# Decoder layer on one core: the attention body laid out anew, with five batches in work

## Chip, core and metric

One NeuronCore of a Trainium2 chip runs the whole program. The metric is the device time of one execution in microseconds (us), lower is better.

## What is computed

One decoder layer over 64 batches of 256 tokens with 256 features, 16 heads of 16 features, a context of 77 rows with 192 features per batch, and a gated feed-forward part with quantised weights and activations. The change touches only the two attention parts:

```python
# linear attention
q, k = relu(q), relu(k)
z = 1.0 / (einsum('bhnd,bhd->bhn', q, k.sum(2) + EPS) + EPS)
kv = einsum('bhnd,bhnc->bhdc', k, v)
x = x + (einsum('bhnd,bhdc->bhnc', q, kv) * z) @ Wout + bout   # q, k, v from layernorm(x) @ Wqkv
# cross attention
scores = einsum('bhid,bhjd->bhij', q2, k2) * hd ** -0.5        # q2 from layernorm(x) @ Wq
x = x + (softmax(scores) @ v2) @ Wo                            # k2, v2 from the context
# then x + down(q(q(gate * sigmoid(gate)) * up)) of layernorm(x), each q a fake quantisation
```

## The kernel before

The program has an attention stage (attention_phase) and four feed-forward stages that start when the normalised result of all 64 batches is known. The attention stage takes one batch at a time through five engines. Each engine has its own `body(b, par, h)`, a hand-written order of its steps for a few neighbouring batches, and `bodies` runs that body for b = -1, 0, 1, a loop over pairs, and 62, 63, 64. Order between engines comes from semaphores alone: `p_...` is raised by TensorE, `v_...` by VectorE, `a_...` by ScalarE, `g_...` by GpSimd, and each counts batches.

The steps of a batch, with the engine and the line of each:

- First norm: statistics (DVE, L469, L476), inverse deviation (POOL, L347, L350), normalise (DVE, L483), transpose of xn1 (PE, L846), its high half as float16 (ACT, L733) and its low half (DVE, L561).
- Queries (PE, L910), keys and values (PE, L954), their evacuation (ACT, L756, L775, L776), the sums over tokens (PE, L973), masked by head (DVE, `kvbd`, L613, L614), numerator and denominator (PE, L983), the quotient `otok` (DVE, L630 to L638), its transpose, halves and projection (PE L846, ACT L792, DVE L561, PE L899), and the first residual x1 (DVE, L663).
- Context: transposed context (PE, L944; ACT, L767, L769), context keys (PE, L883; DVE `kTm`, L625), seven small products that spread them by head (POOL, L360 to L369), context values (PE, L1011; DVE L658, ACT L746).
- Second norm of x1 into xn2, second queries q2T (PE, L910; ACT, L762; DVE, L591), coarse scores in two halves (PE, L854), their row maxima (DVE, L571), the transposed maxima (PE, L997; ACT, L785), the shifted scores (PE, `shifted_rest` L863, L864 and `shifted_pairs` L873, L877), exponentials (ACT, L738), the weighted values (PE, L1024, L1030), the quotient `o2` (DVE, L684, L687), its transpose, halves and projection, the second residual x2 (DVE, L583).
- Third norm of x2 into xn3, its transpose, its copy (ACT) and the store (SP).

Body b works on b-1 (third norm), b (cross attention), b+1 (linear attention) and b+2 (first norm). PSUM has eight banks (`ps`). The coarse and shifted scores of b hold banks 4 to 7, `shifted_rest` bank 3; banks 0 to 3 serve everything else by turns. TensorE's order in body b is: queries b+1, transpose xn2 of b, projection of b-1, second queries of b, context transpose and keys and values of b+1, coarse scores 0, transpose xn3, sums, coarse scores 1, numerator, context keys, maxima, shifted scores, transpose otok, context values, projection of b+1, weighted values of b, transpose xn1 of b+2, transpose o2 of b. The last bodies also carry the preparation of the feed-forward weights (L532 to L549, L840).

Of the kernel before, what the change touches and what calls it, by code (L numbers as in the profile page):

```python
# [28 lines left out]
P = 128  # L29
# [66 lines left out]
def attention_phase(nc, ps, wh, wl, wscale, xmax, ident, xf, ld_xf, st_x2, st_xn, x2_d, xn_d, x, ctx, mask, wqkv, wout, bout,  # L96
# [9 lines left out]
    with stack:  # L106
# [124 lines left out]
        g_k = sem("g_k")  # L231
# [15 lines left out]
        def bodies(eng, body):  # L247


            body(-1, 1, -1)  # L250
            body(0, 0, 0)
            body(1, 1, 0)
            with eng.Fori(1, NB // 2 - 1) as i:
                body(i * 2, 0, i)
                body(i * 2 + 1, 1, i)
            body(NB - 2, 0, NB // 2 - 1)
            body(NB - 1, 1, NB // 2 - 1)
            body(NB, 0, NB // 2)
# [19 lines left out]
        def there(b):  # L278

            return not isinstance(b, int) or 0 <= b < NB  # L280

        @block.sync
        def _(sp):
# [33 lines left out]
            def body(b, par, h):  # L317
                if there(b + 2) and not (isinstance(b, int) and b < 0):
                    load_x(b + 2, par)
                if there(b - 1):  # L320
                    sp.wait_ge(v_x2, b)
                    sp.dma_start(x2_d[b - 1], x2[1 - par][:].rearrange("p t d -> p (t d)")).then_inc(st_x2[1 - par], 16)
                    store_xn(b - 1, 1 - par)
                if there(b + 2) and not (isinstance(b, int) and b < 0):
                    load_ctx(b + 2, par)
# [10 lines left out]
        def _(gp):  # L336
# [20 lines left out]
            def keys(b, par):  # L357
# [3 lines left out]
                gp.wait_ge(g_k, 2 * b + 1)  # L361
                pool.tensor_tensor(kl[:], kTm[:], kh[:], ALU.subtract).then_inc(g_k, 1)
                half = A2[:, None, :, None]
                pool.tensor_tensor(KS[par][:], kh[:, :, None, :].broadcast_to([P, 2, 2, JP]), half.broadcast_to([P, 2, 2, JP]), ALU.mult)
                gp.wait_ge(g_k, 2 * b + 2)
                for part, k in enumerate((kh, kl)):
                    pool.tensor_tensor(K1[par][part][:], k[:, :, None, 0:JA].broadcast_to([P, 2, 2, JA]),
                                       half.broadcast_to([P, 2, 2, JA]), ALU.mult)
                    last = pool.tensor_tensor(K2[par][part][:], k[:, :, None, JA:JP].broadcast_to([P, 2, HG, JB]),  # L369
                                              HM[:, None, :, None].broadcast_to([P, 2, HG, JB]), ALU.mult)  # L370
# [58 lines left out]
            def body(b, par, h):  # L429
                if there(b - 1):  # L430
                    ln_scale(2, b - 1)
                    gp.wait_ge(v_xn[2], b)
                if there(b + 1):
                    add_bias(b + 1, 1 - par, nth(h, par, 1))
                    ones_columns(b + 1, 1 - par)
                    keys(b + 1, 1 - par)
                if there(b + 2):
                    ln_scale(0, b + 2)
# [3 lines left out]
                if there(b + 1):  # L442
                    ln_scale(1, b + 1)

# [3 lines left out]
        def _(dve):  # L448
# [104 lines left out]
            for half in range(2):  # L553
                dve.wait_ge(a_wa, half + 1)
                cut = slice(half * WA // 2, (half + 1) * WA // 2)
# [17 lines left out]

            def body(b, par, h):
                s, t_ = there(b + 1), there(b)
                if t_:
                    dve.wait_ge(a_xn[1], b + 1)
                    low(3, xn2T, NUP, v_xl[1])
                if there(b - 1):

                    dve.wait_ge(p_out, b)
                    dve.wait_ge(st_x2[1 - par], 16 * nth(h, par, -1))
                    vec.scalar_tensor_tensor(out=x2[1 - par][:], in0=ps[:, 4, :].rearrange("p (t d) -> p t d", t=NT),  # L583
                                             scalar=1.0 / (WUP * VUP), in1=x1[1 - par][:], op0=ALU.mult, op1=ALU.add).then_inc(v_x2, 1)
# [3 lines left out]
                if t_:  # L588
                    dve.wait_ge(a_q2, b + 1)
                    ge(dve, p_s, 2 * b)  # L590
                    vec.scalar_tensor_tensor(out=q2T[1][:].rearrange("p k n -> p (k n)"), in0=ps[:, 5, :],  # L591
                                             scalar=QSCALE, in1=q2T[0][:].rearrange("p k n -> p (k n)"),
                                             op0=ALU.mult, op1=ALU.subtract).then_inc(v_q2l, 1)
                if only(b, NB - 1):
                    dve.wait_ge(p_smx, 1)
                    vec.tensor_reduce(smt[:], ps[0:3, 0, 0:P], AX.X, ALU.max).then_inc(v_smx, 1)
                if only(b, NB):
                    low_weights(1)
                if there(b - 1):
                    normalise(2, b - 1, x2[1 - par], xn3)  # L600
                if only(b, -1):
                    block_scales(0)
                    block_scales(1)
                if t_:
                    maxima(b, 0)
                if s:

                    dve.wait_ge(p_agg, b + 2)
                    ge(dve, p_num, b + 1)
                    a = ps[:, 1, 0:2 * (P + 1)].rearrange("p (g c) -> p g c", g=2)  # L610
                    if only(b, -1):
                        dve.wait_ge(g_c, 10)
                    vec.tensor_tensor(kvbd[:, :, 0:P], a[:, :, 0:P], BM[:, None, :].broadcast_to([P, 2, P]), ALU.mult)  # L613
                    vec.scalar_tensor_tensor(out=kvbd[:, :, P:NG], in0=a[:, :, P:P + 1].broadcast_to([P, 2, HG]),  # L614
                                             scalar=ATT_EPS, in1=HM[:, None, :].broadcast_to([P, 2, HG]),
                                             op0=ALU.add, op1=ALU.mult).then_inc(v_bd, 1)
                if t_:
                    maxima(b, 1)
# [3 lines left out]
                if s:  # L622
                    dve.wait_ge(p_kT, b + 2)
                    ge(dve, g_kbd, b + 1)
                    vec.tensor_scalar(kTm[:].rearrange("p g k -> p (g k)"), ps[:, 1, 0:2 * JP], VUP, column(ANY, b + 1),  # L625
                                      ALU.mult, ALU.mult).then_inc(v_kT, 1)
                if s:
                    dve.wait_ge(p_num, b + 2)
                    ge(dve, v_o, b + 1)
                    vec.tensor_scalar(dz[:].rearrange("p t (g h) -> p t g h", g=2),  # L630
                                      ps[:, 0:3:2, 0:2 * NG].rearrange("p t (g c) -> p t g c", g=2)[:, :, :, P:NG],
                                      ATT_EPS, None, ALU.add).then_inc(v_dz, 1)
                    dve.wait_ge(v_dz, b + 2)
                    vec.reciprocal(zz[:], dz[:]).then_inc(v_z, 1)
                    dve.wait_ge(v_z, b + 2)
                    ge(dve, p_oT, b + 1)
                    for t in range(NT):
                        last = vec.tensor_tensor(  # L638
                            otok[:, t, :].rearrange("p (g h i) -> p g h i", g=2, h=HG),
                            ps[:, 2 * t, 0:2 * NG].rearrange("p (g c) -> p g c", g=2)[:, :, 0:P].rearrange("p g (h i) -> p g h i", h=HG),  # L640
                            zz[:, t, :].rearrange("p (g h) -> p g h", g=2)[:, :, :, None].broadcast_to([P, 2, HG, HD]), ALU.mult)
                    last.then_inc(v_o, 1)
                if there(b + 2):
                    dve.wait_ge(ld_x[par], 16 * nth(h, par, 2))
                    stats(0, b + 2, xin[par])
                if there(b + 2):
                    aggregate(0, b + 2)
                late = 2 if only(b, 0) else 1 if only(b, 1) else 0 if only(b, NB - 2) else None
                if s:
                    if late is not None:  # L650
                        spread_levels(late)
                    dve.wait_ge(a_oT, b + 2)
                    low(1, oT, VUP, v_oTl)

                    if late is not None:
                        round_levels(late)
                    dve.wait_ge(p_v, b + 2)
                    vec.scalar_tensor_tensor(out=V2[1 - par][:, :, 0:HD], in0=ps[:, 2, D:2 * D].rearrange("p (h i) -> p h i", h=H),  # L658
                                             scalar=column(VALID2, b + 1), in1=HM16[:, :, None].broadcast_to([P, H, HD]),
# [1121 lines left out]
```

## Time and profile before

| | |
|---|---|
| median of 3 runs | 2694.32 us (2693.64 to 2694.54) |
| profiled execution | 2691.15 us, span 2689.4 us |
| TensorE busy | 2531.5 us, 94% of the span |
| weight loads | 1794.1 us, 67% |
| VectorE, ScalarE, GpSimd busy | 2032.4 (76%), 1252.4 (47%), 808.3 us (30%) |
| mean granted TensorE clock | 0.982 |

The attention stage takes the first 1650 us or so of the span. Matmuls are pipelined: a matmul's row is longer than the time after which the next one starts. So the cost of a piece of TensorE work is read here from start to start of the rows, and a row's "idle before" is only that part of a gap in which nothing was still draining. Groups in a timeline are merged: "x8" is eight instructions.

### The profile page before, as it was taken

The page shows a single profiled execution, that of the slowest core. Times are in us where ns is not written, and L with a number is a line of the kernel's source. Part 1 is how long each engine was busy: PE and PEld are TensorE (multiplying, and loading weights), DVE is VectorE, ACT ScalarE, POOL GpSimd, SP SyncE. Part 2 cuts the span into 40 slices and gives each one's busy share as a digit, 9 for nine tenths or more (in the row PEclk, how much of TensorE's full clock was granted, in tenths as well). Part 3 has the DMA queues.
Part 4 walks back from the last instruction along what each step waited for, and adds up shares of the span by engine and source line. Part 5 has one row for each costly group of instructions (what it writes and reads, how often), then busy time and mean ns, then how long its engine had stood idle before and what let it go on. Part 6 is the DMA issues. An engine that isn't in the chain of part 4 may idle for free. (4 is left out here: it accounts for less than half of the span.)

```text
span 2689.4 us, 58457 instructions
## 1 busy us (share of the span) xinstructions
PE 2531.5 (94%) x19514; PEld 1794.1 (67%) x19514; DVE 2032.4 (76%) x3601; ACT 1252.4 (47%) x1934; POOL 808.3 (30%) x1339
## 2 busy tenths in 40 slices
PE   4999999999999999999999988999999999998999
PEld 3777777777777777777777764444444434447888
DVE  4776677767776777677767766888899999997665
ACT  2343434343434343434343434777688854443333
POOL 2443334333333333333333331222255520000000
PEclk9999999999999999999999997999999999999999
DMA  3011011101110111011101103777689889899997
GB/s 91 26 38 38 29 34 38 38 29 34 38 38 29 34 38 38 29 34 38 38 29 34 38 22 135 266 266 266 222 289 290 287 283 322 303 306 350 331 335 256
DMA packets 169865, 361.39 MB, mean 134 GB/s; under 512 B 22315, under 2 KB 62827, under 8 KB 169835
## 3 DMA queue, kind: packets, MB, share of 16 engines
q1 hardware_dynamic: 144139, 290.75, 32.8%
q10 hardware_dynamic: 25696, 70.27, 6.6%
q8 instruction: 16, 0.26, 0.0%
q14 instruction: 14, 0.11, 0.0%
HBM read 184.79 MB, written 176.16 MB: 134 GB/s over the span
## 5 line engine op out<-in xcount | busy, mean ns | idle before, releaser
L1677 PE MATMUL ps<-R,wh 128*128 (+1 forms) x2304 | 697.6, 381 | 7.3 <-DVE R L1370 4.2
L1677 PE MATMUL ps<-R,wl 128*128 (+1 forms) x1152 | 438.4, 381 | 0.0
L1677 PEld LDWEIGHTS ps<-R,wh 128*128 128x128 f16 x2304 | 226.0, 98 | 300.7 <-issue 20.8
L1752 PE MATMUL ps<-wh,R 128*128 128x256 f16 x1536 | 253.0, 273 | 3.7 <-DVE R L1532 3.7
L1030 PEld LDWEIGHTS ps<-V,expT 128*128 128x128 f32 x2048 | 252.1, 193 | 0.4 <-ACT expT L738 0.4
L1030 PE MATMUL ps<-V,expT 128*128 128x34 f32 x2048 | 252.2, 268 | 0.1
L347 POOL TENSOR_TENSOR ve<-mv,epst 128x2 f32<-128x2 f32 x192 | 43.9, 229 | 652.3 <-DVE mv L476 652.3
L571 DVE TENSOR_REDUCE mtile<-ps 128x16 bf16<-128x1280 f32 x128 | 190.2, 1486 | 49.2 <-PE ps L854 49.2
L738 ACT ACTIVATE expT<-ps 128x512 f32<-128x512 f32 x320 | 176.9, 601 | 100.2 <-PE ps L864 73.9
L1752 PE MATMUL ps<-wl,R 128*128 128x256 f16 x768 | 210.0, 273 | 0.0
L1677 PEld LDWEIGHTS ps<-R,wl 128*128 128x128 f16 x1152 | 113.1, 98 | 129.5 <-issue 1.7
L1624 ACT ACTIVATE uq<-ps,sc 128x1024 int16<-128x1024 f32 x96 | 106.9, 1114 | 140.9 <-PE ps L1677 134.1
L733 ACT ACTIVATE xn1T<-ps 128x512 f16<-128x512 f32 x64 | 38.2, 597 | 283.9 <-PE ps L846 283.8
L1639 ACT ACTIVATE R<-R 128x1024 f16<-128x1024 int16 x96 | 94.4, 1046 | 154.6 <-PE ps L1752 142.2
L1752 PEld LDWEIGHTS ps<-wh,R 128*128 128x128 f16 x1536 | 150.8, 98 | 21.5 <-DVE R L1532 3.7
L954 PE MATMUL ps<-wah,xn1T 128*128 128x512 f16 x512 | 142.4, 380 | 0.0
L350 POOL TENSOR_TENSOR rstd<-ve,mhalf 128x2 f32<-128x2 f32 x192 | 137.0, 714 | 17.4 <-POOL ve L347 4.8
L1376 DVE TENSOR_REDUCE gtop<-gs 128x1024 f32 x96 | 117.1, 1220 | 30.6 <-ACT gs L1560 30.5
L846 PE MATMUL ps<-ident,xn 128*128 128x128 f32 x768 | 125.2, 286 | 15.0 <-DVE o2T L561 7.5
L483 DVE TENSOR_SCALAR xn<-x,mv,rstd 128x256 f32<-128x256 f32 x256 | 95.0, 413 | 56.0 <-POOL rstd L350 56.0
L1485 DVE TENSOR_TENSOR gs<-xf,uq 128x1024 f32<-128x1024 int16 x96 | 117.4, 1224 | 17.9 <-ACT uq L1624 15.9
L561 DVE SCALAR_TENSOR_TENSOR xn2T<-ps,xn2T 128x512 f16<-128x512 f32 x64 | 44.3, 692 | 103.0 <-ACT xn2T L733 103.0
(232 smaller groups left out, 5712.5 us busy)
## 6 DMA issues: line engine op xcount, KB each, us to landing
gate_scratch<-gs ACTq DMA_DIRECT2D x96, 512.0 KB, 3.0
product_scratch<-gs SPq DMA_DIRECT2D x96, 512.0 KB, 4.1
R<-product_scratch SPq DMA_DIRECT2D x96, 512.0 KB, 6.5
gf<-gate_scratch SPq DMA_DIRECT2D x48, 512.0 KB, 4.6
gs<-gate_scratch SPq DMA_DIRECT2D x48, 512.0 KB, 4.7
level_scratch<-gz SPq DMA_DIRECT2D x96, 256.0 KB, 3.1
xf<-level_scratch SPq DMA_DIRECT2D x96, 256.0 KB, 3.4
xin<-in_x SPq DMA_DIRECT2D x64, 256.0 KB, 2.6
```

What stands on the lines that cost most here:

```text
L350: pool.tensor_tensor(rstd[i][:], ve[i][:], mhalf[:], ALU.pow).then_inc(g_rs[i], 1)
L483: last = vec.tensor_scalar(dst[:, t, :], src[:, t, :], mv[i][:, t, 0:1], rstd[i][:, t:t + 1], ALU.subtract, ALU.mult)
L571: vec.tensor_reduce(mtile[:, t, :].rearrange("p (j r) -> p j r", j=NPAIR)[:, :, 0:4], ps[:, 4:8, 0:4 * JP].rearrange("p j (r k) -> p j r k ...
L738: sc.activation(expT[:, c, :, :], ps[:, 3 + c, :].rearrange("p (g n) -> p g n", g=2), ACT.Exp, scale=1.0 / (VUP * VUP)).then_inc(a_e, 1)
L846: last = te.transpose(ps[:, bank, k * N + t * P:k * N + (t + 1) * P], src[:, t, k * P:(k + 1) * P], ident[:])
L954: last = te.matmul(ps[:, 2 * t, :], xn1T[i][:, k, t * P:(t + 1) * P], (wah, wal)[j][:, k * 3 * D + D:(k + 1) * 3 * D], start=(i == 0 and j ...
L1030: last = te.matmul(ps[:, 4 + t, c0:c0 + 2 * (HD + 1)], expT[:, 1 + j, g, t * P:(t + 1) * P], V1[par][:, g * NPAIR + j].rearrange("p a i -> ...
L1376: vec.tensor_reduce(at(gtop, n * NP + j), gs[j][:], AX.XY, ALU.max)
L1485: vec.tensor_tensor(gs[j][:].rearrange("p a c -> p (a c)"), zl[j], uq[j][:], ALU.mult).then_inc(v_p, 1)
L1624: nc.scalar.activation(uq[j][:].rearrange("p (a c) -> p a c", a=2), pair(j), ACT.Copy, scale=sc[:, KU:KU + 1]).then_inc(a_f, 1)
L1677: last = te.matmul(o, lhs[:, w, col:col + P], tokens(n, k, part), start=(k == 0 and q == 0), stop=(k == KC - 1 and q == 2))
L1752: last = te.matmul(o, lhs[par][:, c0:c0 + P], rhs[:, 2, w0:w0 + D], start=(k == 0 and q == 0), stop=(k == FT - 1 and q == 2))
```

## The change

All steps and their instructions stay the same; where and when they run changes.

- One more batch is in work. Body b now covers b-1 to b+3: statistics of b+3, the keys, values, sums, masked sums and context transpose of b+2, queries to first residual of b+1 together with its second norm and its second queries, cross attention of b with its projection and second residual, third norm of b-1. `bodies` runs -2 to 1, a loop over 2 to 59, and 60 to 64.
- Banks: xn2 is transposed into bank 6, o2 into bank 7, second queries go to bank 4, the second projection to bank 5 (all banks of the scores, between the weighted values and the next coarse scores). xn1 uses bank 3, queries and sums bank 2, numerator and keys and values banks 0 and 1, xn3 bank 0, first projection bank 1.
- TensorE, `shifted_pairs` comes before `shifted_rest`, with the otok transpose between them; ScalarE takes the exponentials in the order 1, 2, 0, 3, 4.
- GpSimd: `keys` is cut in two. `score_keys` (L360, L364) runs as soon as the keys are there, `exact_keys` (L362, L367, L369) waits for the third normalise; `add_bias` (L355) waits for the first normalise.
- SP: the loads are for b+3 and stand between the stores of x2 and xn3.
- VectorE's order in body b: maxima 0, normalise b+2, maxima 1, context keys b+1, quotient otok b+1, statistics x2 of b-1, low half of oT, normalise b-1, first residual b+1, V2, low xn1T b+2, normalise b+1, quotient o2 of b, statistics b+3, low xn2T b+1, xmax, low o2T, low q2T b+1, second residual b, masked sums b+2.
- The steps on the feed-forward weights are placed in other bodies (60 to 64) and use banks 0 to 2, with a wait for the copy of xn3.

TensorE's new body, cut to its order:

```diff
+                    pe.wait_ge(v_q2l, b + 1)
+                    pe.wait_ge(g_ks, b + 1)
+                    ge(pe, v_x2, b)
+                    scores(b, par, 0)
...
+                    pe.wait_ge(v_bd, b + 2)
+                    queries(2, 0, xn1T, v_xl[0], b + 2, p_q)
...
+                    context_keys(0)
+                    pe.wait_ge(v_max, 2 * b + 1)
+                    scores(b, par, 1)
...
+                    context_keys(1).then_inc(p_kT, 1)
+                    pe.wait_ge(a_q, b + 2)
...
+                    last.then_inc(p_num, 1)
+                    context_values(0)
...
                     pe.wait_ge(v_max, 2 * b + 2)
-                    ge(pe, a_xn[2], b)
+                    pe.wait_ge(v_kT, upto(b + 2))
...
+                    context_values(1).then_inc(p_v, 1)
                 if t_:
                     pe.wait_ge(a_m, b + 1)
-                    shifted_rest(b, par)
+                    pe.wait_ge(g_kbd, b + 1)
                     shifted_pairs(b, par)
                 if s:
                     pe.wait_ge(v_o, b + 2)
-                    pe.wait_ge(v_kT, b + 2)
-                    transpose_tiles(1, otok, p_oT)
...
+                    transpose_tiles(0, otok, p_oT)
+                if t_:
+                    shifted_rest(b, par)
                 if s:
                     pe.wait_ge(a_oT, b + 2)
-                    project(0, oT, 3, v_oTl, b + 2, p_att)
+                    project(1, oT, 3, v_oTl, b + 2, p_att)
...
+                    transpose_tiles(3, xn1, p_xn[0])
...
+                    transpose_tiles(0, xn3, p_xn[2])
...
+                    weighted_values(b, par)
...
+                    keys_and_values(1)
+                if s:
+                    pe.wait_ge(v_xn[1], b + 2)
+                    transpose_tiles(6, xn2, p_xn[1])
...
                 if t_:
                     pe.wait_ge(v_o2, b + 1)
-                    transpose_tiles(3, o2, p_o2T)
+                    transpose_tiles(7, o2, p_o2T)
+                if there(b + 2):
+                    ge(pe, v_oTl, b + 2)
+                    ge(pe, a_xn[2], b)
+                    keys_and_values(0)
+                if s:
+                    pe.wait_ge(a_xn[1], b + 2)
+                    queries(4, 4, xn2T, v_xl[1], b + 2, p_q2)
+                if t_:
+                    pe.wait_ge(a_o2T, b + 1)
+                    project(5, o2T, 5, v_o2Tl, b + 1, p_out)
...
+                    last.then_inc(p_agg, 1)
...
+                    last.then_inc(p_cT, 1)
```

And GpSimd's:

```diff
             def add_bias(b, par, use):
                 gp.wait_ge(ld_x[par], 16 * use)
+                gp.wait_ge(v_xn[0], upto(b + 2))
...
+            def exact_keys(b, par):
+                if there(b - 2):
+                    gp.wait_ge(v_xn[2], b - 1)
                 pool.tensor_tensor(kl[:], kTm[:], kh[:], ALU.subtract).then_inc(g_k, 1)
```

## Rows read from the trace of the kernel before

**Rows 1.** Tile q2T, VectorE: min/median/max ns, first and last start.

```profile
L591 DVE SCALAR_TENSOR_TENSOR q2T<-ps,q2T x64: 691/692/693, 59.1 to 1609.7; 128x512 f16<-128x512 f32 x64
```

**Rows 2.** Timeline of TensorE: start, us, instructions, idle before and its releaser.

```profile
800.15 0.32 PE L854 MATMUL ps<-KS,q2T 32*128 32x160 f16 x8
...
810.40 0.40 PE L1024 MATMUL ps<-V,expT 128*128 128x136 f32 x2
...
814.82 0.63 PE L846 MATMUL ps<-ident,xn 128*128 128x128 f32 x4
816.16 0.66 PE L846 MATMUL ps<-ident,o 128*128 128x128 f32 x4 [0.71 <-DVE o L687]
816.66 0.38 PE L910 MATMUL ps<-xn1T,wah 128*128 128x256 f16 x2
...
818.33 0.63 PE L846 MATMUL ps<-ident,xn 128*128 128x128 f32 x4 [0.20 <-DVE o2T L561]
818.79 0.38 PE L899 MATMUL ps<-wah,o2T 128*128 128x256 f16 x2
...
821.41 0.57 PE L944 MATMUL ps<-pick,ctxin 77*128 77x80 f32 x4
821.82 0.60 PE L954 MATMUL ps<-wah,xn1T 128*128 128x512 f16 x2
...
824.51 0.32 PE L854 MATMUL ps<-KS,q2T 32*128 32x160 f16 x8
824.75 0.66 PE L846 MATMUL ps<-ident,xn 128*128 128x128 f32 x4
...
826.43 0.32 PE L854 MATMUL ps<-KS,q2T 32*128 32x160 f16 x8
827.08 1.19 PE L983 MATMUL ps<-kvbd,qT 128*128 128x136 f32 x8 [0.34 <-DVE kvbd L614]
828.11 0.57 PE L883 MATMUL ps<-ctxT,wk 128*128 128x80 f32 x4
828.51 0.28 PE L997 MATMUL ps<-identb,mtile 128*128 128x128 bf16 x2
...
830.25 0.51 PE L873 MATMUL ps<-q2T,K 32*128 32x256 f16 x12
...
831.72 1.89 PE L1011 MATMUL ps<-wv,ctxT 128*128 128x256 f32 x8
```

**Rows 3.** Waits of weight loads, 60 to 1600 us: total us, times, longest.

```profile
PEld ps L846 <- DVE o L687: 60.6, 62, 1.9
PEld ps L863 <- ACT mrow L785: 10.3, 63, 0.2
```

**Rows 4.** Windows: us, busy us (instructions) by engine, granted clock, DMA share, GB/s.

```profile
824.90:850.50 25.60, 24.54 (x215) 19.94 (x215) 17.11 (x41) 9.67 (x22) 9.01 (x20) 0.93 0.10 33
```

**Rows 5.** Timeline of VectorE, same batches.

```profile
815.02 0.36 DVE L684 RECIPROCAL rden<-ps 128x32 f32<-128x32 f32 x1 [0.65 <-PE ps L1030]
...
824.88 1.49 DVE L571 TENSOR_REDUCE mtile<-ps 128x16 bf16<-128x1280 f32 x1 [0.83 <-PE ps L854]
826.52 0.42 DVE L613 TENSOR_TENSOR kvbd<-ps,BM 128x256 f32<-128x256 f32 x1
```

**Rows 6.** Line L483, normalise: min/median/max ns.

```profile
L483 DVE TENSOR_SCALAR xn<-x,mv,rstd x256: 392/409/1346, 50.4 to 1638.3; 128x256 f32<-128x256 f32 x128
```

**Rows 7.** Timeline of ScalarE near the start.

```profile
47.38 4.34 ACT L721 ACTIVATE hidden<-msk 77x4960 bf16<-77x4960 uint8 x1
```

**Rows 8.** Timeline of TensorE at the end of the attention stage.

```profile
1583.33 0.32 PE L854 MATMUL ps<-KS,q2T 32*128 32x160 f16 x8
...
1610.69 0.32 PE L854 MATMUL ps<-KS,q2T 32*128 32x160 f16 x8
...
1649.80 0.61 PE L1677 MATMUL ps<-R,wh 128*128 128x512 f16 x1 [4.22 <-DVE R L1370]
```

**Rows 9.** Line L367, GpSimd's spread keys: min/median/max ns.

```profile
L367 POOL TENSOR_TENSOR K<-kh,A x64: 610/614/2128, 44.0 to 1590.2; 128x256 f16<-128x256 f16 x64
```

More of the change, by code:

```diff
@@ L429, in body @@
             def body(b, par, h):
[L430 to L438, printed above, removed]
+                if there(b + 2) and not only(b, -2):
                     if only(b, 0):
@@ L576, in body @@
                 if t_:
-                    dve.wait_ge(a_xn[1], b + 1)
-                    low(3, xn2T, NUP, v_xl[1])
+                    maxima(b, 0)
+                if only(b, NB - 1):
+                    dve.wait_ge(p_smx, 1)
+                    vec.tensor_reduce(smt[:], ps[0:3, 2, 0:P], AX.X, ALU.max).then_inc(v_smx, 1)
+                if there(b + 2) and not only(b, -2):
+                    normalise(0, b + 2, xin[par], xn1)
+                if t_:
+                    maxima(b, 1)
+                if s:
+                    masked_keys(b + 1)
+                    linear_attention(b + 1)
+                if only(b, 0):
+                    spread_levels(2)
+                if only(b, 1):
+                    round_levels(2)
+                if only(b, NB - 4):
+                    spread_levels(1)
+                if only(b, NB - 3):
+                    round_levels(1)
+                if only(b, NB - 2):
+                    spread_levels(0)
                 if there(b - 1):
[L581 to L584, printed above, removed]
                     dve.wait_ge(v_x2, b)
@@ L587, in body @@
                     aggregate(2, b - 1)
[L588 to L596, printed above, removed]
@@ L599, in body @@
                 if there(b - 1):
                     normalise(2, b - 1, x2[1 - par], xn3)
+                if only(b, NB - 1):
+                    for w in range(3):
+                        scale_levels(w)
+                if s:
+                    first_residual(b + 1, 1 - par)
+                    small_values(b + 1, 1 - par)
+                    aggregate(1, b + 1)
+                if there(b + 2) and not only(b, -2):
+                    dve.wait_ge(a_xn[0], b + 3)
+                    low(3, xn1T, NUP, v_xl[0])
@@ L601, in body @@
+                if s:
+                    normalise(1, b + 1, x1[1 - par], xn2)
                 if only(b, -1):
-                    block_scales(0)
-                    block_scales(1)
+                    block_scales(2)
                 if t_:
-                    maxima(b, 0)
-                if s:
[L608 to L616, printed above, removed]
@@ L778, in body @@
+                if there(b + 2) and not only(b, -2):
+                    copy_xn(0, b + 2, 3, xn1T[0], NUP)
                 if only(b, NB):
@@ L976, in body @@
[L976 to L978 removed]
+                if only(b, NB - 1):
+                    te.transpose(ps[0:3, 2, 0:P], sm[:], ident[:]).then_inc(p_smx, 1)
                 if s:
                     pe.wait_ge(v_bd, b + 2)
[L981 to L985 removed]
```

449 lines of the change are left out of this document (229 added, 220 removed).

## The prediction

> **What bounds the kernel now.** The change touches the attention stage alone, so I first asked for its pace, then for what holds TensorE, then for the others. The tile q2T gives the pace: VectorE's low half of the second queries, once per batch, starts first at 59.1 and last at 1609.7 us [rows 1]. That is 1550.6 us for 63 steps, 24.61 us each. TensorE's timeline gives one undisturbed step: the first coarse scores of two neighbouring batches start at 800.15 and 824.51, 24.36 us apart [rows 2]. TensorE is the busiest engine, so the reader should look for the stretches in that step in which it does nothing useful. A row's idle is only part of such a gap, so I take start to start, less the work between.
>
> - Before the transposes of o2 (816.16): the xn1 transposes started at 814.82, and four such transposes take 0.50 (816.16 to 816.66). 1.34 - 0.50 = 0.84 us idle, waiting for the quotient o2 [rows 2, 3].
> - Before the xn2 transposes (818.33): queries started at 816.66 and take 1.31 (a projection and second queries together take 818.79 to 821.41, 2.62). Idle 0.36.
> - Before the numerator (827.08): coarse scores 1 started at 826.43 and take 0.24 (824.51 to 824.75). Idle 0.41, for the masked sums kvbd.
> - Before the shifted scores: the wait for mrow, 10.3 us in 63 times [rows 3], 0.16 in the weight load's own row and some 0.24 start to start.
>
> Together 1.85 us of 24.36 are waits and 22.51 us is work. VectorE is busy 17.11 us of a step and ScalarE 9.67, GpSimd 9.01 [rows 4], so VectorE has over 5 us of room in a step of 22.5. The bound is thus TensorE's work plus handoffs that its order doesn't cover. The rest of 24.61 is disturbance: the step 824.90 to 850.50 took 25.60 at a granted clock of 0.93 [rows 4], 1.24 more than its neighbour. The engine ran part of it at the lower of its two levels, 1.2 GHz, right after the idle time ahead of the o2 transposes. And the last full step (1583.33 to 1610.69, 27.36 us [rows 8]) is long as there is no batch left to fill its waits.
>
> **What the change removes.** No matmul, evacuation or product is added, so the 22.51 us stay. What moves is what stands between producer and consumer. I walk the new order with these durations, time 0 being the start of coarse scores 0 of batch b.
>
> Masked sums to queries: before, from the end of the token sums (826.43) the masked sums needed until 827.08, 0.65 us, VectorE starting at 826.52 [rows 2, 5]. The new order puts the context transpose (821.41 to 821.82, 0.41) and coarse scores 0 (0.24) there: 0.65 of cover for 0.65. Cost 0 to 0.1; I take 0.02, as the two are that close. Queries run 0.26 to 1.57.
>
> Maxima 0 to coarse scores 1: VectorE starts 0.37 after the coarse scores do (824.51, 824.88) and takes 1.49 [rows 5], so PE may go on at some 1.92. Between stand queries and half the context keys (828.11 to 828.51, 0.40): PE arrives at 1.97. Cost 0, slack 0.05.
>
> Maxima 1 to the transposed maxima: VectorE does maxima 0 (to 1.86), normalise b+2 (two of 0.41 [rows 6], pipelined, about 0.7), maxima 1 (to about 4.0), and the context keys kTm, for which PE now also waits (about 4.3, 0.3 to 0.4 for so small a tile). PE has coarse scores 1, keys, numerator (827.08 to 828.11, 1.03), and half the context values (row of 1.89 for all eight, so about 0.9): it arrives at 4.5. Cost 0, slack 0.2. The other half of the values (0.9) now covers mrow, which stalled PE 0.24 before: cost 0, it removes the 0.24.
>
> The quotient otok: shifted_pairs (830.25 to 831.72 holds it and an otok transpose of 0.49, so 0.98) ends at 6.5, the quotient at about 5.6. Cost 0. The oT halves: otok transposed at 7.0; ScalarE has one exponential first and ends oT at 7.8; VectorE's low half takes 0.69 (the same form as in rows 1), to 8.5. PE does shifted_rest (0.98) to 7.96, then the part of the projection that needs the high half only (a third, 0.44), to 8.40, and waits until 8.56. Cost 0.16. Bounds 0 (before, this projection did not wait in that step) and 0.5.
>
> The quotient o2: it took 1.34 us from the end of the weighted values (814.82) to PE's transposes (816.16) before. Now half of the keys and values (821.82 to 824.51 is both, so 1.35) and the xn2 transposes (0.49) stand there, 1.84. The 0.84 goes, slack 0.5. The halves of xn2 and o2 have half the keys and values and the second queries over them (1.35 and 1.31), so the 0.36 goes too.
>
> The seam: PE now waits for v_x2 ahead of coarse scores 0. From the second projection's end the sums (826.43 less 824.75 less a transpose: 1.1 to 1.2) and the context transpose (0.41) run, 1.5 us; VectorE needs some 0.2 to hear, 0.69 to do it, and may still be in the low half of q2T. Slack 0.5. What is queued behind it on VectorE is the masked sums, counted above.
>
> GpSimd: add_bias and exact_keys now wait for VectorE's normalise steps. Behind exact_keys stands the scale of the second norm, and behind that VectorE's normalise b+1 and, in order, the quotient o2. Third normalise ends at about 9.2, the keys' five products take 2.8, the scale 1.0, normalise ends at about 13.8. The weighted values (810.40 to 814.82, 4.42) end at about 14.8, so o2 is not held up, slack about 1.2. SP: loads for b+3 wait for add_bias of b+1, which is early in the body, and the data is due at 16; hidden.
>
> Sum for a step: 22.51 + 0.02 + 0.16 = 22.69. Four edges lie within 0.2 us of zero slack, and my handoffs are read from one step; I add 0.1 and take 22.8. The short stretches at the low clock stood behind TensorE's idle time, which goes; I count none.
>
> The Trainium skill, in "TensorE: Matmul & The Clock Gate", Part 1, says that the slow state is the default and that activity releases it. By that rule a step with 0.2 us of waits keeps the high clock, which is what the sum has; had I kept the disturbances, it would be 10 us more.
>
> **Start, end and sum.** 62 steps of 22.8 are 1413.6. The step of batch 62 has no keys and values, sums, context and xn1 to do: 22.69 - 2.69 - 1.15 - 0.41 - 0.49 = 17.95, and it loses some 3 to waits that nothing covers, 21.2. VectorE's work on the feed-forward weights in bodies 0, 1, 60 and 61 stands ahead of the low half of oT, whose slack it uses up: some 2.5 in all. 1437.3 us in place of 1550.6: 113 less. The start: the extra body does keys and values of batch 0 first, but VectorE's and ScalarE's other work there stays, such as the 4.34 us of the mask [rows 7], now ahead of keys and values of batch 1; by my walk q2T of batch 0 comes 2 us earlier, bounds 5 earlier and 3 later. The end: from coarse scores 0 of batch 63 to the first feed-forward matmul 39.1 us before (1610.69 to 1649.80 [rows 8]); the chain x2, xn3, last weights is the same, with a wait for the copy of xn3 (0.6) and fewer uncovered steps. I take 39, bounds 35 and 42. Behind it nothing changes.
>
> Saving 113 + 2 = 115. On the profiled execution's own 2691.15 that is 2576; the median of the runs is 3.2 higher, so 2579 us. Ends from the bounds: a step of 22.5 (no wait, no allowance) is 19 less; with 4 at the ends, 2556.
>
> **Rivals.** (1) Handoffs cost more. Edges without slack add up when VectorE is late at the seam, where it has a dense run (low half of q2T, residual, masked sums, maxima 0, normalise, maxima 1, keys, quotient) of over 7 us. With 0.3 more at two of them a step is 23.4: 62 x 0.6 = 37 more, 2616. For: slack of 0.02 to 0.2. Against: VectorE has 5 us free in a step, so lateness doesn't grow.
>
> (2) GpSimd's spread keys run beside VectorE and block each other. One of them took 2128 ns at most where the median is 614 [rows 9], 1.5 more. Should two of the four stretch so (3.0), the quotient o2 starts 1.8 late, of which 0.5 is slack: 1.3 a step, 81 in all, 2660. Against: the median shows that beside residual, statistics and low halves nothing stretches, and those are its neighbours again.
>
> (3) Slower than before: the same mechanism with all four at 2128 ns, 6.1 us. Then o2 starts 4.9 late, PE stalls 4.4 in each step, which is 27.2, and the kernel takes 2579 + 62 x 4.4 = 2852. It decides from the point where the keys stretch by 1.2 + 0.5 + 1.8 = 3.5 us.
>
> The normalise step shows the same, 1346 ns at most against 409 [rows 6]. The Trainium skill, in "SBUF — State Buffer", SBUF: two separate sides, has a rule for it that speaks against moving GpSimd's work: an exclusive port pair, held for a whole instruction, the other engine blocked. The maxima in the two rows agree; by it the sum stays if normalise never meets the keys, which the two new waits see to, and becomes (2) or (3) otherwise.
>
> (4) The lower clock comes once in every step after all, as in 824.90 to 850.50: 1.24 x 62 = 77 more, 2656. Against: most steps before had 1.85 us of waits and kept the higher level.
>
> (5) The change does not take the waits out, only moves them: TensorE waits 1.85 us elsewhere, within 0.2% of before. It would need an edge with over 1.5 us missing; I found none.
>
> **How the numbers follow.** Forecast 0.68; (1) 0.16; (2) 0.04; (3) 0.05; (4) 0.04; (5) 0.03. The range runs from 2556 to 2622, which takes in the bounds and (1): 0.82 or so. A difference under 0.2% (5 us) can't be told from none. Faster are the forecast, (1), (2), (4): 0.92; the same 0.02 and slower 0.06, from (3) and (5).
>
> **What would show it.** Tile q2T's starts 1428 to 1440 us apart from first to last; in a step no wait for o2, kvbd, mrow, one of about 0.2 for the low half of oT; PE's granted clock 1.00 nearly throughout; maximum of L367's row as now. Wrong would be a step over 23.1 us, a wait ahead of coarse scores 0 or 1, or spread keys above 0.7 us.

## The result, and the profile after

| | before | after |
|---|---|---|
| median | 2694.28 us (2693.64 to 2694.54, 4 runs) | 2555.51 us (2553.69 to 2556.19, 4 runs) |
| profiled execution | 2691.15 us, span 2689.4 | 2555.39 us, span 2553.6 |
| mean granted TensorE clock | 0.982 | 0.991 |

The ratio is 0.9484, 95% interval 0.9468 to 0.9501: 139 us saved. I had forecast 2579 us with a range of 2556 to 2622, so the kernel is 23.5 us faster than forecast and just below the range.

The pace, as in [rows 1]: tile q2T, VectorE, with min/median/max ns and the first and last start.

```profile
L734 DVE SCALAR_TENSOR_TENSOR q2T<-ps,q2T x64: 691/692/693, 56.4 to 1474.4; 128x512 f16<-128x512 f32 x64
```

The starts are 1418.0 us apart, 22.51 for each of 63 steps, where there were 1550.6 and 24.61. The matching stretches, as in [rows 4, 8], are one step in the loop, the step of batch 62, and the time from there to the first feed-forward matmul (us, busy us by engine PE, PEld, DVE, ACT, POOL, granted clock, DMA share, GB/s):

```profile
800.43:822.95 22.52, 22.41 (x217) 18.84 (x217) 16.42 (x42) 9.50 (x21) 9.14 (x19) 1.00 0.12 38
1453.63:1475.90 22.27, 20.28 (x187) 16.76 (x187) 15.81 (x34) 7.83 (x16) 7.58 (x13) 0.92 0.07 26
1475.90:1511.21 35.31, 20.50 (x163) 16.13 (x163) 27.01 (x52) 11.97 (x20) 3.12 (x4) 0.81 0.18 60
```

TensorE is busy 22.41 of 22.52 us. What is left of its waits stands in its timeline (start, us, instructions), the counterpart of [rows 2]:

```profile
800.43 0.32 PE L901 MATMUL ps<-KS,q2T 32*128 32x160 f16 x8
800.70 0.39 PE L964 MATMUL ps<-xn1T,wah 128*128 128x256 f16 x2
...
805.22 1.08 PE L937 MATMUL ps<-wv,ctxT 128*128 128x256 f32 x4
806.23 0.51 PE L920 MATMUL ps<-q2T,K 32*128 32x256 f16 x12
...
807.71 0.49 PE L910 MATMUL ps<-q2T,K 128*128 128x256 f16 x3
...
808.58 0.38 PE L953 MATMUL ps<-wah,oT 128*128 128x256 f16 x2
808.80 0.38 PE L953 MATMUL ps<-wal,oT 128*128 128x256 f16 x2
809.29 0.61 PE L953 MATMUL ps<-wah,oT 128*128 128x256 f16 x4
...
817.20 0.60 PE L893 MATMUL ps<-ident,o 128*128 128x128 f32 x4
817.63 0.59 PE L972 MATMUL ps<-wah,xn1T 128*128 128x512 f16 x2
...
821.55 1.06 PE L1093 MATMUL ps<-vtok,ktok 128*128 128x129 f32 x8
822.44 0.57 PE L1099 MATMUL ps<-pick,ctxin 77*128 77x80 f32 x4
```

Two matmuls of a projection elsewhere take 0.22 us from start to start; here 808.80 to 809.29 is 0.49. So this one place holds 0.27 us. The waits of weight loads, 60 to 1550 us, name the same place in all 63 steps (total us, times, longest; 0.40 us each, since a weight load can start ahead of its matmul), and the wait for o that headed [rows 3] is down to 1.1 us in two steps:

```profile
PEld ps L953 <- DVE oT L578: 25.0, 63, 0.7
```

The ends of the span, compared with before: the first q2T starts 2.7 us earlier (56.4, was 59.1), the loop is 132.6 shorter, coarse scores 0 of batch 63 stand 0.5 later behind the last q2T, the end of the stage is 3.8 shorter (35.3, was 39.1), and the feed-forward part is 2.8 longer (1511.21 to the end of the span, 1042.4; before 1039.6). That adds up to the 135.8 between the spans. In the eleven kernels below that last part takes 1041.1 to 1045.8; I put its few us down to no step.

### The profile page after: what moved, and what is told of

Its sections match the earlier page's. It is cut to its first block and busy times, and to the rows that moved or that the text cites. A ratio compares the mean times of both kernels' runs of the same rounds, so it can differ in the third digit from the quotient of the medians.

```text
span 2553.6 us, 58227 instructions
## 1 busy us (share of the span) xinstructions
PE 2470.8 (97%) x19514; PEld 1777.7 (70%) x19514; DVE 1985.8 (78%) x3601; ACT 1232.9 (48%) x1934; POOL 803.0 (31%) x1339
## 5 line engine op out<-in xcount | busy, mean ns | idle before, releaser
L780 ACT ACTIVATE expT<-ps 128x512 f32<-128x512 f32 x320 | 170.3, 608 | 99.5 <-PE ps L924 99.0
L355 POOL TENSOR_TENSOR ve<-mv,epst 128x2 f32<-128x2 f32 x192 | 38.4, 200 | 483.9 <-DVE mv L493 483.9
L805 ACT ACTIVATE ktok<-ps 128x256 f32<-128x256 f32 x128 | 49.2, 384 | 273.4 <-PE ps L972 273.4
L972 PE MATMUL ps<-wah,xn1T 128*128 128x512 f16 x512 | 153.5, 382 | 21.2 <-DVE xn1T L578 21.2
L364 POOL TENSOR_TENSOR xb<-xin,bias 128x512 f32<-128x512 f32 x64 | 81.3, 1271 | 211.3 <-DVE xn L500 196.5
L937 PE MATMUL ps<-wv,ctxT 128*128 128x256 f32 x512 | 131.5, 386 | 0.0
```

Source lines behind the costliest of these rows:

```text
L780: sc.activation(expT[:, c, :, :], ps[:, 3 + c, :].rearrange("p (g n) -> p g n", g=2), ACT.Exp, scale=1.0 / (VUP * VUP)).then_inc(a_e, 1)
L937: last = te.matmul(ps[:, 2, part * D:(part + 1) * D], ctxT[:, k, part * P:(part + 1) * P], wv2[:, k, :], start=(k == 0), stop=(k == 1))
L972: last = te.matmul(ps[:, t, :], xn1T[i][:, k, t * P:(t + 1) * P], (wah, wal)[j][:, k * 3 * D + D:(k + 1) * 3 * D], start=(i == 0 and j == ...
```

## Experiments

Unless said otherwise an experiment starts from the changed kernel. Kernels run together share their runs of the kernel before, whose medians were 2693.64 to 2694.55. A time given without a range is that of a single run. Steps are counted as in [rows 1], by the starts of q2T.

**The wait for oT.** If the 0.27 us is a handoff that the new order doesn't cover, an order that starts it earlier must take it out.

```diff
                     context_values(1).then_inc(p_v, 1)
+                if s:
+                    pe.wait_ge(v_o, b + 2)
+                    transpose_tiles(0, otok, p_oT)
                 if t_:
...
                     shifted_pairs(b, par)
-                if s:
-                    pe.wait_ge(v_o, b + 2)
-                    transpose_tiles(0, otok, p_oT)
```

On ScalarE the copy of oT moves ahead of all exponentials.

> The changed kernel with the quotient otok transposed ahead of shifted_pairs, and ScalarE's oT ahead of all exponentials. One step now holds one wait, 0.27 us for the low half of oT. Theory A (TensorE's order sets the time, the wait is lack of cover): 0.98 us more cover, the wait goes, 62 x 0.27 = 17 us less, step 22.25 us. Rival B (the wait only moves): the exponentials start some 0.5 us later and the weighted values wait for them, step stays at 22.5 us.

2537.04 us (2534.39 to 2538.13, 4 runs), ratio to the kernel before 0.9415 (0.9399 to 0.9431). The tile q2T of this kernel:

```profile
L734 DVE SCALAR_TENSOR_TENSOR q2T<-ps,q2T x64: 691/692/693, 57.3 to 1454.2; 128x512 f16<-128x512 f32 x64
```

That is 22.17 us a step and 0.34 less, where the wait held 0.27. TensorE's timeline of this kernel shows the projection without its gap:

```profile
817.61 1.08 PE L936 MATMUL ps<-wv,ctxT 128*128 128x256 f32 x4
818.53 0.60 PE L892 MATMUL ps<-ident,otok 128*128 128x128 f32 x4
819.06 0.51 PE L919 MATMUL ps<-q2T,K 32*128 32x256 f16 x12
...
820.93 0.38 PE L952 MATMUL ps<-wah,oT 128*128 128x256 f16 x2
...
822.24 1.04 PE L892 MATMUL ps<-ident,xn 128*128 128x128 f32 x8
```

The projection takes 1.31 (it was 808.58 to 810.17, 1.59). The second half of the context values takes 0.92 ahead of transposes, where it took 1.01 (805.22 to 806.23) ahead of the shifted pairs with their tiles of 32 rows; the transposes take 0.04 more there (818.53 to 819.06, 0.53). So the wait gave back 0.28 and the new neighbours 0.05: what stands next to what changes a piece's cost by up to 0.1 us.

The other way to give the copy more time is to bring back the order of the kernel before for the shifted scores: rest first, pairs behind the otok transposes, exponentials 0 to 4.

```diff
-                    shifted_pairs(b, par)
+                    shifted_rest(b, par)
...
-                    shifted_rest(b, par)
+                    shifted_pairs(b, par)
```

> The changed kernel with shifted_rest ahead of shifted_pairs again, exponentials in the order 0 to 4, the weighted values waiting for the first three. Between the otok transposes and the projection stands the longer of the two pieces, 0.99 in place of 0.87 us, so the wait of 0.27 should fall to 0.15: 22.4 us a step, 7 us less. If the order mattered for the exponentials, the weighted values wait and it is slower.

2544.2 us, q2T 57.8 to 1461.3, 22.28 a step: 11 us gained where 7 were expected. TensorE's timeline of this kernel, and the waits of its weight loads:

```profile
803.04 0.38 PE L953 MATMUL ps<-wal,oT 128*128 128x256 f16 x2
803.37 0.61 PE L953 MATMUL ps<-wah,oT 128*128 128x256 f16 x4
```

```profile
PEld ps L953 <- DVE oT L578: 14.8, 62, 0.7
PEld ps L953 <- ACT oT L824: 13.1, 62, 0.2
```

The weight loads now wait for both halves of oT, but only the one for the low half shows in the matmuls: 0.33 us from start to start in place of 0.22, a gap of 0.11 where there were 0.27. The second half of the context values, ahead of full tiles again, takes 0.92 in place of 1.01, and the otok transposes 0.53 in place of 0.49. That adds up to 0.21 of the 0.23 us that the step lost. So the swap of the two kinds of shifted scores, which the change made, costs it time by itself.

**Is the work really 22.25?** The new step less its wait is 22.25 us, where I had counted 22.51 of work for the same instructions. Two causes were to be told apart: fp32 transposes cost less or more according to their neighbours (a change of type), or before there was another stop that I had read as work. Three runs put the same four transposes of a constant in different places: among float16 matmuls, among fp32 transposes, and behind the coarse scores.

```diff
                     queries(4, 4, xn2T, v_xl[1], b + 2, p_q2)
+                if s and t_:
+                    for q in range(4):
+                        te.transpose(ps[:, 6, q * P:(q + 1) * P], ident[:], ident[:])
```

> The changed kernel with four more transposes (of the identity, into bank 6, read by nobody) between the second queries and the second projection, both float16. Theory L (a transpose costs 0.109 us in a stream, as its weight load is prefetched, and more only behind a wait or a change of tiling): a step grows by 0.44 us, 27 us in all. Rival N (a change between float16 and float32 work costs by itself): 0.50 to 0.57 us a step, 31 to 35 us.

> The changed kernel with the same four transposes right behind those of o2 (bank 5), so with float32 work ahead of them. Theories L and N: 0.44 us a step, 27 us. With the run among float16 work it tells the two apart: equal under L, 0.06 to 0.13 us a step less under N.

> The changed kernel with the same four transposes (bank 0) right behind coarse scores 0, whose matmuls use 32 rows of the array. Theory L: the first weight load behind a change of tiling is not prefetched, so the four cost up to 0.57 us a step as the xn3 transposes did there before, unless the queries behind them now give that price back (then 0.44). Theory N: 0.44 us plus a change of type, 0.50 to 0.57. No wait should grow, as the masked sums only gain cover.

TensorE's timelines of the first, the second and the third:

```profile
811.66 0.60 PE L1084 MATMUL ps<-ident 128*128 128x128 f32 x4
812.10 0.38 PE L953 MATMUL ps<-wah,o2T 128*128 128x256 f16 x2
```

```profile
808.71 0.60 PE L1077 MATMUL ps<-ident 128*128 128x128 f32 x4
809.15 0.59 PE L972 MATMUL ps<-wah,xn1T 128*128 128x512 f16 x2
```

```profile
816.95 0.65 PE L1001 MATMUL ps<-ident 128*128 128x128 f32 x4
817.44 0.38 PE L964 MATMUL ps<-xn1T,wah 128*128 128x256 f16 x2
```

0.44, 0.44 and 0.49 us for the four. The kernels take 2584.51, 2580.92 and 2585.02 us; by q2T (56.7 to 1499.8, 56.2 to 1499.9, 57.7 to 1503.0) their loops are 25.1, 25.7 and 27.3 us longer, 0.40 to 0.43 a step. A change of type costs nothing here. Behind the tiles of 32 rows the four take 0.05 more.

So I looked for a stop. In the kernel before, TensorE's weight loads, its matmuls and ScalarE around the token sums (three views, a fence each):

```profile
825.32 0.41 PEld L973 LDWEIGHTS ps<-vtok,ktok 128*128 128x128 f32 x3
```

```profile
825.32 1.16 PE L973 MATMUL ps<-vtok,ktok 128*128 128x129 f32 x8
```

```profile
824.89 0.38 ACT L776 ACTIVATE vtok<-ps 128x256 f32<-128x256 f32 x1
```

vtok ends at 825.27, and only then do the first weight load and the first matmul start, together: nothing loaded the weights ahead. In the changed kernel, where nothing is waited for, the first weight load of the sums starts 0.11 us ahead of their first matmul (821.55):

```profile
821.44 0.97 PEld L1093 LDWEIGHTS ps<-vtok,ktok 128*128 128x128 f32 x8
```

The row of the matmul at 825.32 shows no idle time, since the transposes ahead were still draining. But the view of [rows 3] has the wait, in 40 of the steps:

```profile
PEld ps L973 <- ACT vtok L776: 6.6, 40, 0.7
```

To price this stop, the kernel before got its four xn3 transposes twice, right ahead of it:

```diff
+                    if s and t_:
+                        for k in range(KC):
+                            for t in range(NT):
+                                te.transpose(ps[:, 3, k * N + t * P:k * N + (t + 1) * P], xn3[:, t, k * P:(k + 1) * P], ident[:])
                     transpose_tiles(3, xn3, p_xn[2])
```

> The kernel before, with its four xn3 transposes made twice, the second time right ahead of the token sums. Before, the first weight load of the sums and their first matmul both begin just after ScalarE ends vtok: a fifth, hidden stop. Theory A: this stop held about 0.1 us of waiting and 0.1 us of a weight load that nothing covers; 0.44 us of transposes ahead of it then cost only 0.2 to 0.35 us in a step, 13 to 22 us in all. Theory B: the sums never waited, and the step grows by the full 0.44 us, 27 to 28 us in all.

TensorE's timeline of this kernel:

```profile
811.70 0.32 PE L854 MATMUL ps<-KS,q2T 32*128 32x160 f16 x8
811.95 0.66 PE L970 MATMUL ps<-ident,xn 128*128 128x128 f32 x4
812.44 0.60 PE L846 MATMUL ps<-ident,xn 128*128 128x128 f32 x4
812.87 1.06 PE L977 MATMUL ps<-vtok,ktok 128*128 128x129 f32 x8
813.86 0.32 PE L854 MATMUL ps<-KS,q2T 32*128 32x160 f16 x8
```

From coarse scores to coarse scores 2.16 us, against 1.92 before [rows 2]: work of 0.43 cost 0.24, so about 0.2 us was a stop. The sums themselves fell from 1.11 (825.32 to 826.43) to 0.99, and their weight loads wait for vtok once between 60 and 1550 us, where they had waited in 38 steps. The kernel takes 2719.51 us (ratio 1.0096, 1.0081 to 1.0111), 25 more, which by itself would speak for theory B; the loop (58.0 to 1633.8) is 25.2 longer. But 62 steps of 0.24 are only 15. The other 10 are low clock, as the next part shows.

**The low clock.** The kernel before, with the four constant transposes in its longest gap, ahead of those of o2:

```diff
+                if there(b + 2) and t_:
+                    for q in range(4):
+                        te.transpose(ps[:, 1, q * P:(q + 1) * P], ident[:], ident[:])
                 if t_:
                     pe.wait_ge(v_o2, b + 1)
```

> The kernel before, with four transposes of the constant identity into a bank that is free there, placed in TensorE's longest gap of a step (ahead of the transposes of o2, 0.71 us in rows 2); nothing reads them. Theory A: the gap is time spent waiting for VectorE, so 0.44 us of work in it costs nothing, and the step stays at 24.6 us. The stretches of 1.2 GHz in the loop (eight before, one after the change) come and go with TensorE's idle time: with the gap filled they become fewer, and the time falls by up to 10 us. Rival B: they don't follow from the idle time of a step, stay about eight, and the time is that of before within 2 us. Rival C: TensorE is the bound there all the same, and the step grows by 0.44 us, the time by 28.

2682.94 us (2682.15 to 2683.32, 4 runs), ratio 0.9958 (0.9943 to 0.9973): 496 more instructions on the busiest engine, and 11.6 us less. Its timeline, with the idle time ahead of o2 down from 0.71 to 0.27, and o2 as long after xn1 as before (1.35):

```profile
807.85 0.64 PE L846 MATMUL ps<-ident,xn 128*128 128x128 f32 x4
808.33 0.60 PE L1041 MATMUL ps<-ident 128*128 128x128 f32 x4
809.20 0.66 PE L846 MATMUL ps<-ident,o 128*128 128x128 f32 x4 [0.27 <-DVE o L687]
```

Two windows of the kernel before (the granted clock is the third number from the right) and the timeline in the second:

```profile
252.00:256.00 4.00, 3.29 (x19) 2.50 (x19) 2.43 (x4) 1.20 (x2) 0.00 (x0) 0.70 0.00 0
...
840.00:844.00 4.00, 3.48 (x17) 2.73 (x18) 1.85 (x3) 1.04 (x2) 0.00 (x0) 0.58 0.00 0
```

```profile
840.52 1.03 PE L846 MATMUL ps<-ident,o 128*128 128x128 f32 x4 [0.71 <-DVE o L687]
841.34 0.63 PE L910 MATMUL ps<-xn1T,wah 128*128 128x256 f16 x2
```

Right behind the idle time four transposes take 0.82 instead of 0.50: the engine runs at 1.2 GHz for a stretch. Between 60 and 1560 us I count seven such stretches before, none with the gap filled, none in the changed kernel from 60 to 1468, and 15 with xn3 doubled. (The eight and one of the expectation take in the end of the loop as well.) At the 1.24 us that a disturbed step lost [rows 4], seven are 8.7 (the loop with the gap filled is 9.3 shorter) and eight more are 9.9 (the 10 left over above). The first q2T is also 1.9 us earlier (57.2, was 59.1), and the part behind the loop takes 2.2 of that back, which makes the 9.0 between the two profiled spans. Theory A holds for this wait. The changed kernel has none of the seven either, so by the same price some 9 us of its saving, an estimate, are the clock and not the waits. Why the stretches come every twelfth step from 252 on (252, 544, 840, 1132, 1428) and more often with xn3 doubled isn't shown.

**Back to an uncovered o2.** Half the keys and values and the xn2 transposes stand between the weighted values and o2; the block for o2 was moved ahead of both.

```diff
                     weighted_values(b, par)
+                if t_:
+                    pe.wait_ge(v_o2, b + 1)
+                    transpose_tiles(7, o2, p_o2T)
```

> The changed kernel with the transposes of o2 put back right behind the weighted values, as before the change; everything else as changed. Theory A (what the change gained here is cover): the quotient's 1.34 us stand open again in each step, less nothing, so 22.5 becomes 23.85 and the kernel takes 83 us more; if a stop also bares the next weight load, some 0.07 us a step (4 us) on top, and if idle time brings the lower clock back, some 10 us more. Rival (the gain came from the banks and the earlier start of other steps): under 0.3 us a step.

2651.92 us, q2T 58.0 to 1566.9, 23.95 a step, 1.44 more. The timeline of this kernel:

```profile
818.34 0.66 PE L893 MATMUL ps<-ident,o 128*128 128x128 f32 x4 [1.18 <-DVE o L652]
818.83 0.59 PE L972 MATMUL ps<-wah,xn1T 128*128 128x512 f16 x2
```

The place of this one block is worth 96 us of the 139. An undisturbed step (coarse scores 0 at 801.96 and 825.87) takes 23.91, 1.39 more than 22.52: 1.34 for the handoff, and 0.06 as the four transposes behind the stop take 0.49 in place of 0.43 (817.20 to 817.63). The rest of the 1.44 lies in a few disturbed steps at both ends. And the low clock did not come back: one stretch at 76 to 80 us, none between 80 and 1510, with a longer idle time in every step than before. So a gap's length alone doesn't decide it.

The Trainium skill, in "TensorE: Matmul & The Clock Gate", Part 1, has the slow state as the default which activity releases. The filled gap agrees in its direction (seven stretches, then none); that this run keeps the high clock from 80 to 1510 us with 1.18 us idle in each step is a measurement beside it that no run here explains.

**GpSimd's keys.** Two rivals rested on them: longer keys, and keys that meet VectorE. First, four more products of the keys' kind in `exact_keys`, whose results nothing reads:

```diff
                 pool.tensor_tensor(kl[:], kTm[:], kh[:], ALU.subtract).then_inc(g_k, 1)
+                for pad in pads:
+                    pool.tensor_tensor(pad[:], kh[:, :, None, 0:JA].broadcast_to([P, 2, 2, JA]), half.broadcast_to([P, 2, 2, JA]), ALU.mult)
```

> The changed kernel with four more products on GpSimd (into scratch tiles) inside exact_keys, some 2.3 us more there. They delay the scale of the second norm, VectorE's normalise of b+1 and, behind it in order, the quotient o2. Theory (slack as the changed trace shows it: VectorE idle 1.23 us ahead of the quotient, its result 0.39 us early for TensorE): 0.65 us a step, 40 us in all. Without slack 2.3 us a step, 143 us; if the chain doesn't matter, 0.

2599.91 us, 23.17 a step, 0.66 more. Its weight loads wait for the quotient, and for the second norm that stands ahead of it (60 to 1500 us):

```profile
PEld ps L896 <- DVE o L655: 35.0, 61, 0.6
PEld ps L896 <- DVE xn L503: 23.2, 61, 1.9
```

So the chain from keys through scale and normalise to o2 is as I told it for rivals 2 and 3. Then the two new waits of GpSimd were taken out, so that the keys may run beside the third normalise:

```diff
                 gp.wait_ge(ld_x[par], 16 * use)
-                gp.wait_ge(v_xn[0], upto(b + 2))
...
-                if there(b - 2):
-                    gp.wait_ge(v_xn[2], b - 1)
```

> The changed kernel without the two waits of GpSimd for VectorE's normalise steps (add_bias for the first norm's, exact_keys for the third's). Theory P (the two engines block each other): the exact keys now run over the third normalise, a row of that line goes from 0.4 to about 1 us, and the xn3 transposes wait for it by up to 0.5 us a step, 0 to 30 us more. Rival (no blocking, the waits are needless): no row longer, the same time.

2558.74 us, q2T 57.4 to 1475.1: the step is the same. VectorE of the changed kernel, then of this one, then GpSimd of this one:

```profile
809.15 0.73 DVE L500 TENSOR_SCALAR xn<-x,mv,rstd 128x256 f32<-128x256 f32 x2
```

```profile
810.21 1.23 DVE L497 TENSOR_SCALAR xn<-x,mv,rstd 128x256 f32<-128x256 f32 x2
```

```profile
810.05 0.62 POOL L382 TENSOR_TENSOR K<-kh,HM 128x256 f16<-128x256 f16 x1
810.62 0.66 POOL L380 TENSOR_TENSOR K<-kl,A 128x256 f16<-128x256 f16 x1
```

The pair of normalise steps is 0.50 us longer, nearly one product of GpSimd, while the products lengthen by 0.05. The collision is real and small, and VectorE's free time swallows it: in the changed kernel it sat idle for 0.50 us between these two steps and the first residual (810.37). It agrees with the rule that I cited from the Trainium skill, "SBUF — State Buffer", SBUF: two separate sides (an exclusive pair, the other engine blocked for an instruction); the two waits avoid it and bring no time here.

**The mask, and the fastest version.** On top of the first experiment, ScalarE's copy of the masks (4.34 us [rows 7]) moved ahead of all bodies:

```diff
-                if only(b, -1):
-                    hide(2, NB)
...
+            hide(2, NB)
             bodies(act, body)
```

> The kernel of e1 (otok transposed ahead of the pairs, context copied ahead of all exponentials), and the copy of batch masks that ScalarE makes at 47.55 us for 4.34 us moved ahead of all bodies, where ScalarE is idle from 27.3 to 32.6 us. Theory: the mask stands on the path of the start, so the first q2T begins 2.4 to 4 us earlier than e1's 57.3, the step stays at 22.17 us, and the time is some 2534 us. Rival: the start is held by DVE and GpSimd, which work beside ScalarE there; then q2T begins where it did, and the time is e1's 2537 within 1 us.

2535.62 us (2532.25 to 2536.63, 5 runs), ratio 0.9409 (0.9396 to 0.9422). q2T starts at 55.2 and ends at 1452.0: the same 22.17 a step, 2.1 us earlier, less than the 2.4 to 4 expected. The medians differ by 1.4 us, within the spread of either, so the time doesn't tell the two versions apart; only the profile shows a gain. Either version beats the changed kernel by 18 us or more.

## Why the prediction missed

The mechanism was right: the four waits I listed went, no other engine became the bound, rivals 1 to 5 did not occur. The size was off by 19.3 us in the loop (1437.3 forecast, 1418.0 measured), and one term of the sum, the work of a step, carries most of that.

- **The work of a step, the step that failed.** "No matmul, evacuation or product is added, so the 22.51 us stay." 22.25 stayed. I had called everything work that was not one of four waits. A fifth stop, ahead of the token sums, sat in it and was worth 0.2 us; it had no idle time in its row, and the run with xn3 doubled shows it. The other 0.06 is a net of edges between pieces, read from rows and isolated by no run. A piece that stands ahead of tiles of 32 rows takes 0.1 more. For shifted_rest that was 0.98 in the kernel before (829.27 to 830.25) and is 0.87 now (807.71 to 808.58):

```profile
829.27 0.50 PE L863 MATMUL ps<-q2T,K 128*128 128x256 f16 x3
```

  There are three such places in either order (the ends of the keys and values, the token sums and shifted_rest before; of the context transpose, half the context keys and the context values now), so this cancels. What doesn't cancel is, among others, that the o2 transposes took 0.50 behind their wait and take 0.43 in a stream, and the numerator 1.03 behind its wait and 0.97 now (803.27 to 804.24): I had read the weight load behind a stop as work too.
- **The allowance.** I added 0.1 for edges without slack. None waits, although several were close: queries start 0.27 behind coarse scores 0 (800.43 to 800.70), with no stop. That is 0.1 a step for nothing. With the work it is 0.36 a step too much, and 0.02 for the masked sums.
- **The handoff of oT.** I took 0.16, with bounds 0 and 0.5; it took 0.27. ScalarE's copy began 0.20 after the transposes ended and VectorE's half followed (808.54), as walked: from the end of the transposes to the second part of the projection it took 1.58 us (807.71 to 809.29), forecast 1.56. What was short is the cover, shifted_rest at 0.87 in place of 0.98, the 0.11 by which the wait is longer. The error has the other sign.
- **The sum.** 22.8 forecast, 22.51 measured: 62 x 0.29 is 18. Work, allowance and masked sums say 0.38 too much, the handoff 0.11 too little, which leaves 0.27. Batch 62 took 22.3 in place of 21.2; the 2.5 us for the feed-forward weights' steps in bodies 0, 1, 60 and 61 didn't come. 18 + 2.5 - 1.1 is the 19.3.
- **Start and end.** Start: 2.7 earlier, forecast 2. End: 35.3, forecast 39, near the bound of 35. The window of the kernel before for the same stretch:

```profile
1610.69:1649.80 39.11, 25.02 (x161) 20.18 (x161) 24.10 (x44) 12.29 (x20) 0.89 (x2) 0.60 0.14 48
```

  161 matmuls kept TensorE busy for 25.02 us at a granted clock of 0.60; after the change 163 take 20.50 at 0.81. I had kept the duration of the old chain, low clock and all. That this difference in clock accounts for the 3.8 us is argued, not shown by a run of its own. Kernels with this end speak for it: from the last q2T to the first feed-forward matmul it takes 37.4 us at a granted clock of 0.75 (first experiment), 36.8 at 0.81 (the changed kernel) and 36.1 at 0.86 (without GpSimd's waits).
- **From profile to median.** I added 3.2 us, as the profiled execution of before stood below its median. After the change the two are 0.1 apart, which alone is 3 us of the miss. Had I left this out, the range would have held the time, by 3 us and with the failed step still in it. The whole: 19.3 for the loop, 0.7 for the start, 3.7 for the end and 3 here, less 0.5 behind the last q2T and 2.8 in the feed-forward part, come to 23.4 of the 23.5 us.
- **The range.** Its low end used a step of 22.5, "no wait, no allowance", which is the old work and so had the failed step in it. The measured step without a wait is 22.17.
- **Keys and clock.** The longest spread key is 616 ns (2128 before [rows 9]) and the median 614, so rivals 2 and 3 had no ground; the run with longer keys shows that their price was right where they occur. The clock stayed high, as I had counted. The filled gap shows that the wait for o2 had a part in the old low stretches; the run with o2 uncovered shows that such a wait doesn't bring them by itself, so my reason, that they go with the idle time, is only half borne out.

## What to carry over

Work is not "the step less the waits that carry an idle time": look also for a piece whose first weight load starts together with its first matmul, read what ended just before, and go through the waits of the weight loads to the small ones (6.6 us for vtok stood there). When a change removes waits, let the low end of the range stand below the old work by such stops, and test the order of each handoff's two sides: here moving the otok transposes ahead of their neighbour, with ScalarE's copy, gave 18 us more. A long gap is best filled with work that is there anyway; even useless work in it paid 11 us, mostly through the clock.

## What was not expected of the hardware

- Behind a stop the first weight load starts together with the first matmul and not 0.11 us ahead, and the piece takes longer by 0.06 to 0.12 us: four transposes 0.49 in place of 0.43 (uncovered o2), the token sums 1.11 in place of 0.99. The sums take 0.89 where the change puts them, no longer ahead of coarse scores (821.55 to 822.44).
- Four fp32 transposes of 128x128 take 0.44 us in a stream, among float16 matmuls as among fp32 transposes; a neighbour with tiles of 32 rows adds 0.05 (behind it) to 0.1 (ahead of it).
- Four useless transposes in an idle gap made a kernel 0.42% faster (0.27 to 0.57), mostly since seven stretches at 1.2 GHz went away. A longer idle time in each step, in another order, brought one, at the start, and none in the next 1400 us.
